# One-hot builds, PSUM operands and the two scatters of a four-layer graph network on one core

### Which function is being tuned?

```python
edge_index = jnp.stack([src, dst])
h = relu(layernorm(x)); x = x + gat(h, edge_index)            # layer 0, 4 heads of 64
h = relu(layernorm(x)); x = x + filter_conv(h, edge_attr_20)  # layer 1
h = relu(layernorm(x)); x = x + gated(h, src, dst, edge_weight, edge_weight_n2)
h = relu(layernorm(x)); x = x + gat_stack(h)                  # layer 3, two attentions of 32

# layer 1
filt = silu(rbf @ Wf1 + bf1) @ Wf2 + bf2
agg = segment_sum(x[col] * filt, row)
# layer 2
a_in = segment_sum(feat_in[src] * iw[:, None], dst)
a_out = segment_sum(feat_out[dst] * ow[:, None], src)
```

### What does the change do?

`counts` and `weights_in` are built in one pass: the one-hots of the first pass are float32 instead of bf16, the destination's one-hot and its product with the edge weight lie side by side, and one matmul of 250 columns replaces one of 125. ScalarE copies two pairs of blocks at a time out of four banks, in place of one out of eight, and issues the stores of both matrices. The second pass keeps `weights_out` alone. The index row that VectorE compares with, and the edge weights that it multiplies with, are copied to PSUM and read there. The first scatter has at most eight transfers under way, counted by two semaphores. The scatter by source may begin before the last filter is stored; its loads beyond the first 64 groups are issued by SyncE. The slots that no edge fills are blanked by 12 large DMAs from ScalarE's queue at the start, where 99 indirect transfers filled them after the scatter; VectorE's work for their positions goes, and its sort takes four parts for each block instead of five.

```diff
+        ohs = view(o_oh_b, LANES, 2 * CT_G * LANES).rearrange("p (r j k) -> p r j k", r=2, j=CT_G)
...
+        ohw = view(o_ohw, LANES, 4 * CT_G * P).rearrange("p (r j a k) -> p r j a k", r=2, j=CT_G, a=2)
+        ohd, wdd = ohw[:, :, :, 0, :], ohw[:, :, :, 1, :]
...
+            return ps[4 + n % 3][0:P, 0:D]
+        iota_p = ps[7][:, 0:LANES]
+        W_RUN = (512 - LANES) // CT_G
+        run_w = ps[7][:, LANES:512]
+        IN_RUN = 512 // CT_G
+        def weights_at(n):
+            return 512 * (4 + n // IN_RUN) + CT_G * (n % IN_RUN)
...
+        by_fours = [s["scattered_c"], s["scattered_o"]]
+        of_fours = [len([c for c in range(EC) if c // 4 % 2 == k]) for k in range(2)]
...
+            for h in (2, 3):
+                sp.dma_start(as_b[:, h, :], scores_of(h)).then_inc(s["as_in"], 16)
+            sp.wait_ge(s["sorted_s"], 1)
+            for g in range(S2_EARLY, S2_G):
+                sp.wait_ge(ringed[g % SLOTS], 16 * ring_count(g - SLOTS))
+                sp.dma_start(ring_s[:, g % SLOTS, :, :], vf[:, TG * g:TG * (g + 1), :]).then_inc(fst[g % SLOTS], 16)
...
+                        four, rest = divmod(begun, 4)
+                        if rest == 0 and four >= 2:
+                            pool.wait_ge(by_fours[four % 2], 16 * 4 * (four // 2))
+                        begun += 1
                         G.indirect_dma_start(slots_c, bass.IndirectOffsetOnAxis(ap=pos_c[:, j, q:q + 1], axis=0),
-                                             rec_c[:, c, :], None).then_inc(s["scattered_c"], 16)
+                                             rec_c[:, c, :], None).then_inc(by_fours[four % 2], 16)
...
-            pool.wait_ge(s["scattered_c"], 16 * EC)
-            for sl in range(SLOTS):
-                pool.wait_ge(fst[sl], 16 * (EP // GE_C))
-            def ring_count(g):
-                return sum(1 + min(TG, EC - TG * k) for k in range(g % SLOTS, g + 1, SLOTS))
-            def ring_load(g):
+            pool.wait_ge(s["blank_s"], 16 * 12)
+            def early_load(g):
+                pool.wait_ge(fst[g % SLOTS], 16 * (g // SLOTS + 1))
                 if g >= SLOTS:
                     pool.wait_ge(ringed[g % SLOTS], 16 * ring_count(g - SLOTS))
-                pool.dma_start(ring_s[:, g % SLOTS, :, :], vf[:, TG * g:TG * (g + 1), :]).then_inc(ringed[g % SLOTS], 16)
-            ring_load(0)
-            ring_load(1)
+                G.dma_start(ring_s[:, g % SLOTS, :, :], vf[:, TG * g:TG * (g + 1), :]).then_inc(ringed[g % SLOTS], 16)
+            for k in range(2):
+                pool.wait_ge(by_fours[k], 16 * of_fours[k])
+            for g in range(2):
+                early_load(g)
             for g in range(S2_G):
-                if g + 2 < S2_G:
-                    ring_load(g + 2)
-                pool.wait_ge(ringed[g % SLOTS], 16 * (1 + (ring_count(g - SLOTS) if g >= SLOTS else 0)))
+                if g < S2_EARLY:
+                    if g + 2 < S2_EARLY:
+                        early_load(g + 2)
+                    pool.wait_ge(ringed[g % SLOTS], 16 * (1 + (ring_count(g - SLOTS) if g >= SLOTS else 0)))
+                else:
+                    pool.wait_ge(fst[g % SLOTS], 16 * (FILTERS + (g - S2_EARLY) // SLOTS + 1))
...
-            for k in range(PADS):
-                G.indirect_dma_start(slots_s, bass.IndirectOffsetOnAxis(ap=pos_pad[:, k:k + 1], axis=0),
-                                     fill_s, None).then_inc(s["scattered_c"], 16)
...
+            act.wait_ge(s["filled"], 1)
+            for n in range(12):
+                a, b = T * n // 12, T * (n + 1) // 12 + n // 11
+                act.dma_start(vs[:, a:b, :], fill_s.unsqueeze(1).to_broadcast([LANES, b - a, S_REC]))\
+                    .then_inc(s["blank_s"], 16)
...
+            def store_counts(g):
+                blk, d0 = divmod(PAIRS * g, NT)
+                cut, to = slice(PAIRS * (g % 3), PAIRS * (g % 3 + 1)), slice(P * d0, P * (d0 + PAIRS))
+                for v, frm in ((v_ct, stage_c), (v_in, stage_in)):
+                    act.dma_start(v[:, blk, to], frm[:, cut, :].rearrange("p b k -> p (b k)")).then_inc(st_c[g % 3], 16)
...
+            sums_out(ends_i, s["cb_mm"], s["cb_ev"], st_c, 2, begin_counts, store_counts,
+                     ((stage_c, 0, P), (stage_in, P, P)))
...
+            sums_out(ends_w, s["wb_mm"], s["wb_ev"], st_w, 1, begin_weights, store_weights,
+                     ((stage_out, 0, LANES),))
...
+            def half_at(word, j):
+                return ((word >> (3 * j + 1)) & (7 << (BANK_BIT - 1))).with_bounds(min_val=0, max_val=7 * HALF)
             def pair_counts(it, sl):
                 _, words[:] = nc.values_load_multi_w_load_instructions(tables[0:1, bass.ds(4 * (2 * it + sl), 4)],
                                                                        [mybir.EngineType.PE])
-                turn_wait(pe, s["cb_oh"], 2, 2, it, sl)
+                turn_wait(pe, s["cb_oh"], 3, 2, it, sl)
                 for k in range(CT_G // TG):
                     pe.sem_inc(s["go"], 1)
                     pe.wait_ge(s["cb_free"], (words[k] >> FREE_BIT) & (1024 - 1))
                     for j in range(TG):
-                        at = ((words[k] >> (3 * j)) & (7 << BANK_BIT)).with_bounds(min_val=0, max_val=7 * 512)
-                        MM(psall[:, bass.ds(at, P)], ohs[:, sl, TG * k + j, :], ohd[:, sl, TG * k + j, :],
+                        MM(psall[:, bass.ds(half_at(words[k], j), 2 * P)], ohs[:, sl, TG * k + j, :],
+                           ohw[:, sl, TG * k + j, :, :].rearrange("p a k -> p (a k)"),
                            start=False, stop=False, skip_group_check=True).then_inc(s["cb_mm"], 1)
             pe.wait_ge(s["tab_in"], 16)
-            write_banks(8, s["cb_mm"])
+            write_banks(4, s["cb_mm"])
...
-                        at = ((words[k] >> (3 * (j % TG) + 1)) & (7 << (BANK_BIT - 1))).with_bounds(min_val=0, max_val=7 * HALF)
-                        MM(psall[:, bass.ds(at, P)], wohs[:, r, j, :], wdd[:, r, j, :],
-                           start=False, stop=False, skip_group_check=True)
-                        MM(psall[0:P, P:][:, bass.ds(at, P)], wohd[:, r, j, :], wds[:, r, j, :],
+                        MM(psall[0:P, bass.ds(half_at(words[k], j % TG), P)], wohd[:, r, j, :], wds[:, r, j, :],
...
+            link(V.tensor_copy(iota_p, iota[:, :]))
             def of_tiles(records, n, at, width):
                 return records[:, n, bass.ds(at, CT_G)].unsqueeze(2).to_broadcast([LANES, CT_G, width])
-            by_s = iota[:, :].unsqueeze(1).to_broadcast([LANES, CT_G, LANES])
-            by_d = iota[:, 0:P].unsqueeze(1).to_broadcast([LANES, CT_G, P])
-            def pair_onehots(it, sl):
+            by_s = iota_p.unsqueeze(1).to_broadcast([LANES, CT_G, LANES])
+            by_d = iota_p[:, 0:P].unsqueeze(1).to_broadcast([LANES, CT_G, P])
+            for n in range(0, W_STEPS, IN_RUN):
+                width = CT_G * min(IN_RUN, W_STEPS - n)
+                last = V.tensor_copy(psall[:, weights_at(n):weights_at(n) + width],
+                                     pay_c[:, C_W, CT_G * n:CT_G * n + width])
+            link(last)
+            def pair_onehots(n):
+                it, sl = divmod(n, 2)
                 turn_wait(dve, s["cb_mm"], CT_G, 2, it, sl, back=2, base_=1)
-                at = CT_G * (2 * it + sl)
+                at = CT_G * n
+                V.tensor_tensor(ohd[:, sl, :, :], by_d, of_tiles(pay_c, C_D, at, P), ALU.is_equal)\
+                    .then_inc(s["cb_oh"], 1)
                 V.tensor_tensor(ohs[:, sl, :, :], by_s, of_tiles(pay_c, C_S, at, LANES), ALU.is_equal)\
                     .then_inc(s["cb_oh"], 1)
-                V.tensor_tensor(ohd[:, sl, :, :], by_d, of_tiles(pay_c, C_D, at, P), ALU.is_equal)\
-                    .then_inc(s["cb_oh"], 1)
-            skewed(dve, T1 // CT_G // 2, 2, [(pair_onehots, 0)])
+                turn_wait(dve, s["cb_oh"], 3, 2, it, sl, c=1)
+                weights = psall[:, weights_at(n):weights_at(n) + CT_G]
+                V.tensor_tensor(wdd[:, sl, :, :], ohd[:, sl, :, :], weights.unsqueeze(2).to_broadcast([LANES, CT_G, P]),
+                                ALU.mult).then_inc(s["cb_oh"], 1)
+            for n in range(W_STEPS):
+                pair_onehots(n)
...
-                V.tensor_tensor(oh[:, f % 2, :, :], iota[:, 0:P].unsqueeze(1).to_broadcast([LANES, F_T, P]),
+                V.tensor_tensor(oh[:, f % 2, :, :], iota_p[:, 0:P].unsqueeze(1).to_broadcast([LANES, F_T, P]),
...
             def weighed(n):
-                dve.wait_ge(s["wb_oh"], 2 * n + 1)
-                V.tensor_tensor(wds[:, n % 2, :, :], wohs[:, n % 2, :, 0:P], of_tiles(pay_w, C_OW, CT_G * n, P), ALU.mult)\
-                    .then_inc(s["wb_w"], 1)
-                dve.wait_ge(s["wb_oh"], 2 * n + 2)
-                V.tensor_tensor(wdd[:, n % 2, :, :], wohd[:, n % 2, :, :], of_tiles(pay_w, C_W, CT_G * n, P), ALU.mult)\
-                    .then_inc(s["wb_w"], 1)
```

(112 more changed lines are left out.)

98 lines of the change are left out of this document (19 added, 79 removed).

### What did one profiled run look like?

How to read it: one execution, slowest core, us unless ns; L and a number is a source line. 1 busy time by engine, 2 the same in 40 slices (tenths; PEclk the granted TensorE clock), 3 DMA queues, 4 the chain that set the end, 5 groups by cost and what they waited for, 6 DMA issues and landing times.

```text
span 6985.2 us, 91208 instructions
## 1 busy us (share of the span) xinstructions
PE 5016.2 (72%) x24764; PEld 3349.2 (48%) x24765; DVE 4693.3 (67%) x6464; ACT 2210.8 (32%) x5169; POOL 3698.4 (53%) x2854
## 2 busy tenths in 40 slices
PE   8942999995665436888566666666678999983748
PEld 5621788872221432333256556556566454770213
DVE  7587777655665998999777667667676000138897
ACT  4532333334441224555322222222205000132424
POOL 0027777768888998888167777778770000000000
PEclk9999999995555668999788888888888999966877
DMA  1001444447666976665356555555561233107674
GB/s 35 1 1 25 128 138 138 139 145 246 218 217 210 268 227 225 225 210 173 104 168 193 188 185 190 186 186 189 187 143 46 111 133 132 64 3 217 183 213 141
DMA packets 615811, 1070.74 MB, mean 153 GB/s; under 512 B 275605, under 2 KB 379563, under 8 KB 600258
## 3 DMA queue, kind: packets, MB, share of 16 engines
q1 hardware_dynamic: 347652, 529.72, 24.5%
q0 software_dynamic: 141712, 348.35, 16.4%
q10 hardware_dynamic: 126126, 188.65, 7.9%
HBM read 683.30 MB, written 383.06 MB: 153 GB/s over the span
## 4 chain that ended last, share of the span: by engine, by line
PE 34%; DVE 24%; issue 14%; POOL 13%; DMA 12%; ACT 2%; SPq 1%; ACTq 0%; DVEq 0%; POOLq 0%
POOL arena L956 13%; PE psall L1451 10%; DVE arena L2136 8%; DVE arena L2104 5%; PE psall L1475 4%; PE psall L1610 3%; DMA arena<-weights_out 3%; DMA arena<-table_x,arena 3%; DVE arena L2331 2%; DMA arena<-weights_in 2%; PE psall L1540 2%; DVE arena L2129 2%; PE psall L1347 2%; PE psall L1350 2%; DMA arena<-counts 1%
## 5 line engine op out<-in xcount | busy, mean ns | idle before, releaser
L956 POOL DMA_INDIRECT arena<-table_x,arena x904 | 1374.8, 1521 | 519.3 <-issue 296.2
L942 POOL DMA_INDIRECT slots_by_src<-arena,pos_s x806 | 1255.3, 1557 | 248.0 <-issue 245.0
L917 POOL DMA_INDIRECT slots_by_block_pair<-arena x806 | 825.3, 1024 | 714.5 <-DVE arena L1926 444.1
L1517 PE MATMUL psall<-arena 128*65 128x312 f32 (+3 forms) x3000 | 947.0, 439 | 223.8 <-DVE arena L2136 223.8
L1540 PE MATMUL psall<-arena 128*125 128x256 f32 x1808 | 574.1, 486 | 561.5 <-DVE arena L2188 561.4
L1540 PEld LDWEIGHTS psall<-arena 128*125 128x125 f32 x1808 | 438.8, 249 | 670.6 <-DVE arena L2188 579.3
L1451 PE MATMUL psall<-shared_w,arena 128*128 128x256 f32 x3264 | 750.4, 383 | 0.0
L1517 PEld LDWEIGHTS psall<-arena 128*65 128x65 f32 (+1 forms) x3000 | 328.9, 129 | 841.2 <-DVE arena L2136 589.1
L2129 DVE SCALAR_TENSOR_TENSOR arena<-arena,as 128x625 f32<-128x625 f32 x750 | 645.9, 862 | 34.1 <-DMA arena<-dst_terms 34.0
L1451 PEld LDWEIGHTS psall<-shared_w,arena 128*128 128x128 f32 x3264 | 605.9, 191 | 74.4
L1553 PE MATMUL psall<-arena 128*128 128x125 f32 x2880 | 559.8, 276 | 75.7 <-DVE arena L2214 74.9
(11 more groups left out here) (337 smaller groups left out, 8313.4 us busy)
## 6 DMA issues: line engine op xcount, KB each, us to landing
arena<-slots_by_src SPq DMA_DIRECT2D x113, 1040.0 KB, 6.1
arena<-counts SPq DMA_DIRECT2D x375, 312.5 KB, 3.3
filters<-arena ACTq DMA_DIRECT2D x204, 520.0 KB, 2.8
arena<-filters POOLq DMA_DIRECT2D x202, 520.0 KB, 4.8
counts<-arena SPq DMA_DIRECT2D x125, 312.5 KB
arena<-counts SPq DMA_DIRECT2D x25, 1562.5 KB
weights_in<-arena ACTq DMA_DIRECT2D x125, 312.5 KB
weights_out<-arena ACTq DMA_DIRECT2D x125, 312.5 KB
```

The costliest lines, as they stand in the source:

```text
L917: G.indirect_dma_start(slots_c, bass.IndirectOffsetOnAxis(ap=pos_c[:, j, q:q + 1], axis=0), rec_c[:, c, :], None).then_inc(s["scattered_c" ...
L942: G.indirect_dma_start(slots_s, bass.IndirectOffsetOnAxis(ap=pos_s[:, c:c + 1], axis=0), ring_s[:, g % SLOTS, c % TG, :], None).then_inc(r ...
L956: G.indirect_dma_start(hg[:, f % 2, j, :], None, t_x1, bass.IndirectOffsetOnAxis(ap=pay_s[:, f % 2, j, S_IDX:S_IDX + 1].bitcast(I32), axis ...
L1517: last = MM(ps[gat_bank(n, wn, h_, c)][0:F + 1, 0:z - a], rows, g["e1"][:, q % RE, a:z], start=(b == 0), stop=(b == NT - 1))
```

### How long did it take before?

| | |
|---|---|
| median of 3 runs | 6991.81 us (6982.21 to 6993.44) |
| the profiled execution | 6987.11 us |
| its span | 6985.2 us |
| mean granted TensorE clock | 0.84 of full speed |
| busy PE, VectorE (DVE), ScalarE (ACT), GpSimd (POOL) | 5016.2, 4693.3, 2210.8, 3698.4 us |
| DMA traffic | 1070.74 MB, 153 GB/s over the span |

### What was predicted before the run?

Gather and count stages were taken to decide, with GpSimd's issuing close to the gather's bound. Gather -295, count +50, first scatter and blanks +15 summed to -230 us: 6760 us, range 6610 to 6930 us.

### What happened to the run time?

Slower: a run takes 3.2% more time than it did.

The change made the kernel slower. The changed kernel took 7211.78 us (median of 8 runs, 7199.7 to 7216.36), the kernel before 6990.22 us (median of 8, 6975.14 to 7090.84). The ratio is 1.0317, 95% interval 1.0304 to 1.0329. The profiled execution took 7202.13 us, its span is 7200.4 us.

What follows compares the result with a forecast made beforehand.

Steps and rivals of the forecast that it cites:

- blanks in the queues at the start: Start and first scatter: blanks in the queues, together with the scatter's new waits, may cost 15 us.
- The gather stage: Gather: only products of two SBUF operands hold GpSimd up; 12.8 us per step, 295 us gained over 113 steps.
- counter-case: PSUM operands don't free GpSimd: gather gains some 60 us, count stage and first scatter lose 130, 7060 us; slower 0.11.
- The count stage: Count stage: VectorE's builds 5.14 us per step, matmuls perhaps 0.32 us each; step about 5.9 us, 50 us lost.
- The low clock: Count stage and first scatter: low TensorE clock and DMA contention together lose 130 us; slower given 0.11.
- the scatter by source: Scatter by source: was hidden and stays so; its early start and the pads give next to nothing.
- The first scatter's limit: First scatter, ending 12 us before the filters: its new waits, with blanks in the queues, may cost 15 us.

### Why was the prediction wrong?

Forecast was 6760 us with a range of 6610 to 6930 us and 0.85 for faster; the kernel took 7211.78 us, 3.2% more than before. The direction was lost by one term.

- **The cause: the blanks hold ScalarE for 403 us.** The change writes 120 MB of blanks (12 DMAs of 9,750 to 10,010 KB) as the first thing that ScalarE does. The prediction put "blanks in the queues at the start", together with the first scatter's waits, at 15 us: it thought of their traffic as something that others would meet, and never asked what the engine that issues them does in the meantime. That step failed: the blanks cost 375 us. ScalarE's sequencer stood in the twelve issues from 2.00 to 405 us, where it should have copied TensorE's transposes, and the first filter matmul came at 1085.5 in place of 710.1 us. (In the kernel before its first own instruction stood at 29 us, so 403 us of issues cost about 375.) With the same twelve DMAs issued by SyncE it came at 709.0 us and the kernel took 6838.2 us, 374 us less than the changed kernel, while the DMA engines were about as full (share 0.98 to 1.05, 1.09 before). In every kernel run here the first filter matmul came 680 to 681 us after ScalarE's first own instruction, wherever that stood between 28.9 and 440.8 us. An estimate of the size was open beforehand: 120 MB at the 271 GB/s that the kernel before reached in its fullest window take some 440 us. That an issuer is held for as long as its data move, no row read before shows. The Trainium skill, "Perfetto Trace Analysis", in its section "DMA Instruction — HWDGE", says that the bar of such a DMA on the sequencer's track ends once its descriptors have been generated, and that data movement isn't in it. The trace agrees in that a blank landed 79.0 us (median) after its issue began, later than its bar ended. But only the first bar was short, 0.4 us for 10 MB; the others, 34.7 to 48.7 us, last about as long as 10 MB take at 283 GB/s.

- **The gather stage: right, in mechanism and size.** Forecast was that only products of two SBUF operands hold GpSimd up, and 295 us gained. The stage went from 1758.3 to 1438.8 us, 319.5 less, or 12.7 us per step where 12.8 was forecast. With the index row and the weights back in SBUF, and the work unchanged, it took 1701.5 us: 263 us are the place of the operands, which leaves 57 us for the work that left, where the prediction's counter-case had 60. An issue takes 0.95 us beside a build with one operand in PSUM, and 2.95 us when it meets the product of two SBUF operands; beside a build with both operands in SBUF one took 2.33 us. The Trainium skill, "SBUF — State Buffer", "Who interferes with whom", says that VectorE's instruction with two SBUF inputs contends with a GpSimd instruction that reads SBUF, and one with at most one SBUF input, outside its two-port modes, doesn't; the traces agree, 1.48 against 1.12 us for a mean issue.

- **The count stage: direction right, size off by 83 us.** Forecast was a step of 5.9 us, 50 us lost; it was 6.5 us (785.4 us for 120), 133 us lost. The mis-sized number is the matmul: 574.1 us for 1808 records was read as 0.32 us per float32 matmul; it measured 0.46. The gather has 904 matmuls, so each stands as two records; a bf16 matmul of the count stage before stood as one (1440 records for 1440 tiles), the float32 one as two (2880), at 0.231 us each, 0.46 us per tile and 5.5 us per step, above VectorE's 5.2. Neither VectorE's third build nor ScalarE's copies set it: with nearly all of VectorE's third product left out the stage took 787.4 us, with half of ScalarE's copies left out 777.2 us. With 125 columns in place of 250 it took 766.1 us, but at a granted clock of 0.79 in place of 0.97, so what the columns cost stays open. The low clock that the counter-case feared didn't come; it was 0.50 of full speed in this stage before and 0.97 to 0.99 after. Open is also how the 120 us in which TensorE idles within the stage would go; it waits in part for ScalarE's hand-over of banks (64 us), and half the copies don't shorten that. In the changed kernel a shorter stage would not have shortened the time by itself, as the next point says.

- **A term that was missing: SyncE's order.** The prediction held the scatter by source hidden. Its last loads, which the change gave to SyncE, each wait until GpSimd has scattered an older one, and they kept the first attention's terms waiting for about 24 us: VectorE waited 44.6 us for them in place of 20.6. From 1930 us to the attention at 3198 us the chain that ended last, followed back from the last instruction, ran through this scatter and not through the count stage: with the count stage 19 us shorter, by half the columns, VectorE only waited longer, 67.3 us. With all the loads on GpSimd it waited 21.7 us, and the kernel, with the blanks on SyncE as well, took 6793.2 us, 45 us less than with the blanks alone moved.

- **The first scatter's limit: no cost seen.** The prediction had it, with the blanks, in the 15 us. From first to last issue the scatter took 1094.8 us before and 1075.3 us after, with 4.6 us of waiting for transfers in it. No kernel without the limit was run.

With the blanks issued by SyncE, and the rest of the change as it was, the kernel took 6838.2 us, which the range would have held: the step that failed is the price of those twelve issues. It is still 78 us above the forecast, and errors of both signs are in that. The largest: the count stage cost 86 us more than forecast and SyncE's queue 33 us, the gather stage gained 22 us more.

### What carries over to other kernels?

Before a bulk DMA is given to an engine, divide its bytes by the DMA rate and ask what that engine has to do in this time; an engine with nothing to do is a better issuer, and the traffic itself may cost nothing (here 375 us against about none). The same goes for waits in a queue that is served in order: a load that waits for a slow consumer holds up whatever stands behind it. Where GpSimd's indirect DMAs bound a stage, one operand of VectorE's two in PSUM can be worth more than the work that one removes, and before a float32 matmul is priced from a count of records, check how many records one matmul has.

### What was not expected of the hardware?

- 12 DMAs of 10 MB from one queue took their issuer 0.4 us for the first and 34.7 to 48.7 us for each of the others on ScalarE, with a median of 35.3 us; on SyncE the shortest took 0.4 us too, the median one 38.1 and the longest 39.0 us. The small store that SyncE issued right behind them took 40.6 us to issue, 0.27 us without them.
- Blanks that brought the DMA traffic of the first phase to 245 and 263 GB/s slowed none of its engines: TensorE was busy for 220.35 us of the first 250, 220.01 us without them, and the first filter matmul came at 709.0 us, 710.1 without them.
- With 125 columns in place of 250 in the count stage's float32 matmuls the granted clock of the stage fell from 0.97 to 0.79 of full speed, and 24 passes took 5.45 us at 0.52 and 4.29 us at 1.00.
- The custom reduction of the mask stage holds GpSimd up as well: its issues beside it took 3.2 us, those right after it 0.96 us. Rows of GpSimd and VectorE in the changed kernel:

```profile
3145.77 3.41 DVE L2112 CUSTOM_DVE_ANT_0 arena<-arena 125x3125 f32<-125x3125 f32 x1
3146.87 3.15 POOL L947 DMA_INDIRECT slots_by_src<-arena,pos_s  x1 [0.31 <-issue]
...
3153.78 0.96 POOL L947 DMA_INDIRECT slots_by_src<-arena,pos_s  x1 [0.30 <-issue]
```
